# A gated cross-attention, latent self-attention and mixture-of-experts block: values weighed in two halves, and new orders of work in the stages behind

**Profiler page.** The page is one execution under the profiler, slowest core; times in us unless marked ns, Lnnn a source line. Parts: engine busy times, 40 slices in busy tenths (PEclk is TensorE's granted clock), DMA queues, the critical chain, the costliest instruction groups (busy, mean ns, idle before and its releaser), DMA issues.

```text
span 1332.9 us, 23925 instructions
## 1 busy us (share of the span) xinstructions
PE 1165.2 (87%) x6640; PEld 742.4 (56%) x6641; DVE 910.2 (68%) x2075; ACT 686.0 (51%) x1531; POOL 328.9 (25%) x549
## 2 busy tenths in 40 slices
PE   3899999999999999988899988998888679999980
PEld 2344545455454545443566656665667567888860
DVE  4777777777877687753667868886754556666655
ACT  2166666565656565646556655666543224444430
POOL 1001001010101010033233447541442503444440
PEclk9599999999999999989999999999988789999995
DMA  4313332322323232222024235424556322333329
GB/s 111 81 26 72 65 89 64 76 63 62 78 64 88 64 88 60 65 63 80 16 103 135 79 119 181 146 87 133 190 196 207 111 64 65 103 98 100 99 78 376
DMA packets 68822, 134.82 MB, mean 101 GB/s; under 512 B 13216, under 2 KB 37152, under 8 KB 68768
## 3 DMA queue, kind: packets, MB, share of 16 engines
q1 hardware_dynamic: 61088, 112.05, 29.7%
q0 software_dynamic: 6528, 17.90, 3.7%
q10 hardware_dynamic: 1152, 4.19, 0.8%
HBM read 61.16 MB, written 40.98 MB: 77 GB/s over the span
## 4 chain that ended last, share of the span: by engine, by line
PE 66%; DVE 16%; issue 7%; DMA 5%; ACT 3%; SPq 2%; POOL 1%; DVEq 0%; ACTq 0%; POOLq 0%
PE at_ps_s L632 11%; PE at_ps_o L655 8%; PE at_ps_s L1947 8%; PE at_ps_t L643 6%; DVE xa_row_max L516 6%; PE at_ps_t L1232 3%; PE at_ps_m L1263 2%; PE at_ps_m L1934 2%; PE at_ps_m L1196 2%; PE at_ps_m L612 2%; PE at_ps_m L1208 2%; PE at_ps_o L1246 2%; PE at_ps_m L579 2%; PE at_ps_m L1900 2%; DMA mo_xT<-x_moe_scratch 2%
## 5 line engine op out<-in xcount | busy, mean ns | idle before, releaser
L516 DVE TENSOR_REDUCE xa_row_max<-at_ps_s 128x1 f32<-128x512 f32 x512 | 329.4, 684 | 145.9 <-PE at_ps_s L632 144.8
L412 ACT ACTIVATE xa_probs<-at_ps_t 128x512 f32<-128x512 f32 x512 | 285.1, 596 | 187.3 <-PE at_ps_t L643 186.3
L632 PE MATMUL at_ps_s<-xa_k_slab,xa_q_slab 96*128 96x512 f32 x512 | 249.3, 493 | 19.4 <-DMA xa_q_slab<-xa_q_lo 8.7
L643 PE MATMUL at_ps_t<-xa_q_slab,xa_k_slab 100*128 100x512 f32 x512 | 211.7, 417 | 0.4 <-ACT xa_probs L412 0.4
L632 PEld LDWEIGHTS at_ps_s<-xa_k_slab,xa_q_slab 96*128 96x128 f32 x512 | 100.6, 197 | 184.2 <-DVE xa_row_max L516 150.7
L655 PE MATMUL at_ps_o<-xa_probs,xa_v_aug 128*32 128x512 f32 x1024 | 137.4, 608 | 1.0 <-ACT xa_probs L412 0.9
L333 POOL TENSOR_TENSOR xa_tick<-xa_tick 128x1 f32<-128x1 f32 x40 | 7.7, 192 | 452.7 <-PE at_ps_o L655 373.4
L643 PEld LDWEIGHTS at_ps_t<-xa_q_slab,xa_k_slab 100*128 100x128 f32 x512 | 97.8, 192 | 24.2 <-ACT xa_probs L412 11.8
L1755 ACT ACTIVATE mo_s_act<-at_ps_s 128x256 f32<-128x256 f32 x72 | 27.6, 383 | 106.7 <-PE at_ps_s L1947 106.7
L1232 PEld LDWEIGHTS at_ps_t<-xa_ident,sa_probs 128*128 128x128 f32 x512 | 60.8, 147 | 32.4 <-issue 25.5
L941 POOL TENSOR_TENSOR sa_tick<-sa_tick 128x1 f32<-128x1 f32 x90 | 17.8, 203 | 238.7 <-ACT mo_w_hi L1718 96.5
(11 more groups left out here) (217 smaller groups left out, 2437.5 us busy)
## 6 DMA issues: line engine op xcount, KB each, us to landing
mo_x_tiles<-rows_x_scratch SPq DMA_DIRECT2D x72, 129.0 KB, 2.1
xa_k_slab<-xa_k_hi SPq DMA_DIRECT2D x128, 64.0 KB, 2.4
xa_q_slab<-xa_q_hi SPq DMA_DIRECT2D x64, 128.0 KB, 2.4
ro_x_rows<-sa_xn SPq DMA_DIRECT2D x16, 512.0 KB, 4.1
mo_y_in<-rows_y_scratch SPq DMA_DIRECT2D x16, 512.0 KB, 8.7
mo_stage<-in_w13T SPq DMA_DIRECT2D x9, 512.0 KB, 8.3
xa_xt<-in_x SPq DMA_DIRECT2D x8, 512.0 KB, 3.4
xa_k_slab<-xa_k_lo SPq DMA_DIRECT2D x64, 64.0 KB, 2.3
```

What stands on the lines that cost most here:

```text
L412: act.activation(probs[:, i % 8, :], ps_t[:, i % T_BANKS, :], ACT.Exp, scale=DK ** -0.5).then_inc(exp_done, 1)
L516: dve.tensor_reduce(row_max[:, par, t, c:c + 1], ps_s[:, i % S_BANKS, :], AX.X, ALU.max).then_inc(max_done, 1)
L632: pe.matmul(ps_s[:, i % S_BANKS, :], q_slab[0:96, 2 * p + c // 2, t * P:(t + 1) * P], k_slab[0:96, HP * p + c, :], start=True, stop=True). ...
L643: pe.matmul(ps_t[:, i % T_BANKS, :], k_slab[0:100, HP * p + h, c * P:(c + 1) * P], q_slab[0:100, 2 * p + h // 2, :], start=True, stop=True ...
```

**Timings so far.**

| | us |
|---|---|
| median of 3 runs | 1332.83 |
| the profiled execution | 1334.75 |
| its span in the trace | 1332.9 |
| TensorE matmul busy (PE) | 1165.2 (87%) |
| VectorE busy (DVE) | 910.2 (68%) |
| ScalarE busy (ACT) | 686.0 (51%) |
| PE busy in 150 to 550 us (cross attention) | 384.5 of 400 |
| PE busy in 700 to 950 us (self attention) | 226.2 of 250 |
| PE busy in 950 to 1100 us (shared expert) | 115.6 of 150 |

**Reference program.**

```python
x = x + tanh(g_xattn) * xattn(layernorm(x), ctx, ctx)     # 16 heads of 16, 512 keys, context width 128
x = x + tanh(g_ffn) * ffn(layernorm(x))

# xattn: softmax(q k^T / 4) v per head, then Wo
# ffn:
nx  = rmsnorm(X) * g1
Q, Kc, Vc = nx @ Wq.T, nx @ Wkc.T, nx @ Wvc.T              # 4 heads of 64 share one key and one value head
X   = X + softmax(Q Kc^T / 8) Vc @ Wo.T
xf  = rmsnorm(X) * g2
topw, topi = top_k(softmax(xf @ Wr.T + bias), 2)           # 2 of 8 experts
X   = X + swiglu(xf; shared) + sum(softmax(topw) * swiglu(xf; expert topi))
```

**Modification.** It has four parts.

1. In cross attention the values of a key tile are weighed in two calls of 256 queries each: the first half after the score pair `h == 1`, the second after `h == 3`. Each half is four matmuls, as the whole was. The completion is signalled by the second half.
2. In self attention VectorE adds the residual (`add_res`) straight after the row maxima of units 2 and 3, ahead of the copy of the turned probabilities and the division; the logits are taken between the two row maxima of unit 0.
3. The weights of an expert are loaded at the end of the body before the one that uses them, and ScalarE rounds their four pieces in units 0 to 3, formerly 1, 2, 4 and 6.
4. Behind self attention, SyncE issues the loads of the shared expert's blocks 3, 6 and 7 earlier: 3 ahead of the last weights, 6 and 7 ahead of the wait for the scatter.

```diff
-A_AT, PV_AT = 1, 1
+A_AT, PV_AT = 1, (1, 3)
...
-        def weigh_values(b, k, first=False):
+        def weigh_values(b, k, half, first=False):
...
+            if half == 0:
+                pe.wait_ge(exp_done, 64 * b + HP * k + HP)
+                if p == 0:
+                    pe.wait_ge(v_ready, QT * b + c + 1)
+                if c == 0 and not (first and p == 0):
+                    pe.wait_ge(o_copied, 4 * b + p)
+            q = slice(half * T // 2, (half + 1) * T // 2)
             for j in range(HP):
-                mm = pe.matmul(ps_o[32 * j:32 * j + 32, :], v_aug[:, c, HP * p + j, :],
-                               probs[:, (HP * k + j) % 8, :], start=(c == 0), stop=(c == QT - 1),
+                mm = pe.matmul(ps_o[32 * j:32 * j + 32, q], v_aug[:, c, HP * p + j, :],
+                               probs[:, (HP * k + j) % 8, q], start=(c == 0 and half == 0), stop=(c == QT - 1),
                                skip_group_check=True)
-            mm.then_inc(pv_done, 1)
+            if half == 1:
+                mm.then_inc(pv_done, 1)
...
-                    if h == PV_AT and k > 0:
-                        weigh_values(b, k - 1, first)
-                    elif h == PV_AT and not first:
-                        weigh_values(b - 1, 15)
+                    if h in PV_AT and k > 0:
+                        weigh_values(b, k - 1, PV_AT.index(h), first)
+                    elif h in PV_AT and not first:
+                        weigh_values(b - 1, 15, PV_AT.index(h))
...
             if lo < 0:
-                experts["w_free"](sp, b - 1, 0)
                 load_res(b - 1)
-                experts["load_w"](sp, b - 1, 0)
...
+            if lo < 0 < hi:
+                experts["w_free"](sp, b, 0)
+                experts["load_w"](sp, b, 0)
...
-                if u in (1, 2, 4, 6) and lo < 0:
-                    experts["w_high"](act, b - 1, 0, (1, 2, 4, 6).index(u))
+                if u < 4 and lo < 0:
+                    experts["w_high"](act, b - 1, 0, u)
...
             for a in range(2):
+                if a == 1 and u == 0 and lo < -1:
+                    dve.wait_ge(logits_done, b - 1)
+                    route["take_logits"](dve, b - 2, ps_m)
...
-                    maxima(b, u)
-                if u == 0 and lo < -1:
-                    dve.wait_ge(logits_done, b - 1)
-                    route["take_logits"](dve, b - 2, ps_m)
+                    maxima(b, u, lo)
+                if u in (2, 3) and lo < 0:
+                    add_res(b - 1, u - 2)
...
-                if u in (2, 3) and lo < 0:
-                    add_res(b - 1, u - 2)
...
+        load_x(sp, 3)
         w_free(sp, N_W - 1, 0)
         load_w(sp, N_W - 1, 0)
         store_base(B - 1)
-        load_x(sp, 3)
...
         load_x(sp, 5)
+        load_x(sp, 6)
+        load_x(sp, 7)
         sp.wait_ge(*route["scattered"])
...
         load_base(5, B)
-        load_x(sp, 6)
-        load_x(sp, 7)
```

More of the change, by code:

```diff
@@ L695, in tensor @@
         body(B - 1, last=True)
-        weigh_values(B - 1, 15)
+        for half in range(2):
+            weigh_values(B - 1, 15, half)
         tail["tensor"] = task
@@ L925, in join @@
             cross["all_stored"](sp)
+            experts["load_w"](sp, 0, 0)
         store_xf(0)
@@ L1094, in normalize, with maxima @@
                                   ALU.subtract, ALU.mult).then_inc(xn_ready, 1)
-        def maxima(b, u):
+        def maxima(b, u, lo):
             g, v = unit(b, u, 2), (u + 2) % UNITS
             for a in range(2):
+                if a == 1 and u == 0 and lo < -1:
+                    dve.wait_ge(logits_done, b - 1)
+                    route["take_logits"](dve, b - 2, ps_m)
                 dve.wait_ge(s_ready, 2 * g + a + 1)
```

**After the run.** The kernel now needs 2.4% less time.

The changed kernel takes 1299.79 us (median of 4 runs, 1295.82 to 1303.94) where the kernel before takes 1332.68 us (4 runs, 1327.9 to 1334.43): a ratio of 0.9759, 95% interval 0.9719 to 0.9799, or 33 us less. The profiled execution has a span of 1298.1 us.

What follows compares the result with a forecast made beforehand. The prediction took TensorE to bound all three stretches, so only its idle time or added work counts. Cross attention -2, self attention -17 and shared expert -11 us summed to 1333 - 30 = 1303 us, range 1286 to 1326.

Steps and rivals of the forecast that it cites:

- Self attention, forecast -17 us: Self attention: TensorE's waits of 12.9 and 6.9 us for the residual addition nearly all fall away, a little returns: -17 us.
- Shared expert, forecast -11 us: Shared expert: ScalarE's wait up to 11.3 us for an activation block and TensorE's 12.1 us behind it; earlier loads: -11 us.
- Cross attention, forecast -2 us: Cross attention: quiet tiles, tiles filling existing waits and tiles that pay nearly cancel: -2 us over eight sequences, within 15 either way.
- The price of a quiet key tile: Cross attention, key tile without side task: two halves of 1.70 us take 3.40 us instead of 3.55, 0.15 us won.
- The sum's 1.80 us: Cross attention, quiet key tile: the two score pairs behind a weighing block end 1.80 us after its start.
- The price of a paying step: Cross attention, tiles with projections: TensorE has no wait for maxima, and the second half adds about 0.33 us of switching.
- the third kind: Cross attention: three or four tiles where the half fills an existing wait for a maximum or a copy; no size each.
- strongest way to slower: Cross attention: no tile hides the second block, 128 x 0.33 = 42 us against 20 won elsewhere, 1355 us; chance of slower 0.09.
- its own two terms: Behind cross attention: self attention's residual addition, -17 us, and the shared expert's earlier block loads, -11 us.

**Why the prediction was right in its main lines, and wrong about cross attention.**

The main cause of the measured 33 us is the order of work behind cross attention. With all new orders and the values weighed in one block, the kernel took 1288.39 us, a ratio of 0.9695; the split into halves alone took 1344.68 us, a ratio of 1.0118. Together they make 1299.79 us. Two of these orders, tried alone, brought most of it: the residual addition moved forward on VectorE took off 21 us, and the earlier block loads 10 us.

**Self attention, forecast -17 us.** The prediction read two waits of TensorE, 12.9 and 6.9 us, for a residual addition that stood last in VectorE's work of its unit, and expected nearly all of them to fall away. That was right, and too small: the stage became 26.3 us shorter (290.5 to 264.2). With this addition moved and nothing else changed the kernel lost 21 us, and a body of the loop 4.00 us (44.57 to 40.57). The rows were read over part of the stage; over all of it these waits were 14.5 and 7.7 us, and almost nothing came back. The other two orders on this stage, early weights and early logits, were given no time, and were worth about 7.5 us of the span: 620.8 us behind cross attention without them, 613.3 with them (4.8 us by the medians).

**Shared expert, forecast -11 us.** The term was the wait of 12.1 us behind the load of an activation block that SyncE had put behind the scatter. The wait went (2.8 us is now the longest of its kind), and with only these loads moved the stretch shrank by 15.9 us, with the whole change by 19.3. In idle time of TensorE the term came out near, 12.5 us less, but that the size fits is in part luck: the next wait, for a product that VectorE computes behind the tables, grew from 2.0 to 6.8 us, and other waits fell, one of 3.9 us for ScalarE's `sa_moeT` among them. What the term left out is the clock: for the same matmuls TensorE was busy 79.0 us at a mean granted clock of 0.82 before, and 72.2 us at 0.91 after. Time in which TensorE stood still was paid twice.

**Cross attention, forecast -2 us: this step failed.** A sequence is 16 steps, one key tile of one pack of heads each, and the prediction halved the block of weighed values in all of them. The price of a quiet key tile, one without projections, was exact: 3.40 us, as the sum said, and with the halves only in six such steps of each sequence the kernel was faster (ratio 0.9960). (The sum's 1.80 us runs to the start of the last score tile and not to its end; as all its terms run from start to start, that changes nothing.) Wrong was the balance of the tiles. The roundings of the row maxima, one for each four of the 16 steps of a sequence, show it. The kernel before, ScalarE's timeline, from step 7 of one sequence to step 7 of the next:

```profile
307.99 0.59 ACT L402 ACTIVATE xa_m_hi<-at_ps_m 4x512 fp32r<-4x512 f32 x1 [1.64 <-PE at_ps_m L594]
...
324.13 0.59 ACT L402 ACTIVATE xa_m_hi<-at_ps_m 4x512 fp32r<-4x512 f32 x1 [0.66 <-PE at_ps_m L594]
...
339.58 0.59 ACT L402 ACTIVATE xa_m_hi<-at_ps_m 4x512 fp32r<-4x512 f32 x1 [0.26 <-PE at_ps_m L594]
...
357.34 0.59 ACT L402 ACTIVATE xa_m_hi<-at_ps_m 4x512 fp32r<-4x512 f32 x1
...
379.08 0.59 ACT L402 ACTIVATE xa_m_hi<-at_ps_m 4x512 fp32r<-4x512 f32 x1 [1.64 <-PE at_ps_m L594]
```

The changed kernel, the same view:

```profile
314.25 0.59 ACT L402 ACTIVATE xa_m_hi<-at_ps_m 4x512 fp32r<-4x512 f32 x1 [2.40 <-PE at_ps_m L594]
...
330.01 0.59 ACT L402 ACTIVATE xa_m_hi<-at_ps_m 4x512 fp32r<-4x512 f32 x1 [0.66 <-PE at_ps_m L594]
...
344.88 0.59 ACT L402 ACTIVATE xa_m_hi<-at_ps_m 4x512 fp32r<-4x512 f32 x1
...
362.90 0.58 ACT L402 ACTIVATE xa_m_hi<-at_ps_m 4x512 fp32r<-4x512 f32 x1
...
385.81 0.59 ACT L402 ACTIVATE xa_m_hi<-at_ps_m 4x512 fp32r<-4x512 f32 x1 [2.40 <-PE at_ps_m L594]
```

Steps 8 to 11 went from 16.14 to 15.76 us and steps 12 to 15 from 15.45 to 14.87: these eight, six of them quiet, win 0.96 us a sequence. Steps 0 to 3 went from 17.76 to 18.02 and steps 4 to 7, where projections fill TensorE and VectorE has its pauses already, from 21.74 to 22.91: these pay 1.43 us, 0.29 us for each of the last four. The balance of a sequence is +0.47 us where the prediction's -2 us made it -0.25. The price of a paying step held (0.29 us, forecast 0.33). What failed is the third kind, three or four tiles in which the half was to fill an existing wait: with six tiles that win 0.15 us and five or six that pay 0.33, the sum needed some 1.0 to 1.3 us a sequence from them, a price for which no row was given. Outside the six quiet steps and steps 4 to 7, the other six steps together lost about 0.2 us.

The six sequences of the loop (94.3 to 521.3 us before, 98.1 to 528.9 after) are 3.8 us longer in all: 0.47 us in each of the last four and about 1 us in each of the first two.

The 0.3 us is what a block costs besides its columns: 0.33 us from a score tile to the block behind it (324.90 to 325.23) against 0.24 us from one score tile to the next (324.66 to 324.90), 0.33 instead of 0.24 again in the first pair behind it, and 0.14 us in the block (0.57 us for 256 queries, 1.00 us for 512, so 0.43 for the columns of a half). The block uses four groups of 32 columns between tiles of 128. The Trainium skill, "TensorEngine Tiling (Array Packing)", section "Key Properties", says that a change of the tiling mode drains TensorE. The gaps of 0.33 instead of 0.24 us agree with that; that the drain makes them is not shown.

Cross attention ends 10.8 us later in all, and the rest lies at the two ends of the stage, which the prediction had not looked at: about 3.8 us up to step 7 of the first sequence (4.6 in the stretch shown below, less 0.8 by which its first rounding came earlier) and 3.1 us from step 7 of the seventh to the end. In the last sequence the steps from 8 on have no row maxima to wait for, and there the halves only cost: 1.8 us more from its step 7 to the end of the stage. And in the first and in the last sequence TensorE's clock was lower for longer. The stretch in the first sequence between two roundings, before, in busy time by engine with the granted clock third from last:

```profile
60.00:76.00 16.00, 15.00 (x68) 7.65 (x68) 13.18 (x29) 10.46 (x20) 1.43 (x3) 0.89 0.01 2
```

and in the changed kernel:

```profile
59.00:80.00 21.00, 19.39 (x94) 10.05 (x93) 13.61 (x30) 10.82 (x20) 1.43 (x3) 0.72 0.01 2
```

From rounding to rounding it took 16.3 us before (59.59 to 75.86) and 20.8 us after (58.84 to 79.67), 4.6 us more. With the split alone the same stretch took only 0.6 us more than before, so this part is not a fixed price of the split. There the last sequence paid instead: 3.8 us more up to its step 7, at a lower clock, where the changed kernel paid 1.2.

The forecast in all, 1303 us with 1286 to 1326, held because two gains were sized too small by about 9 and 8 us and one cost was missed by 13. That the sum came out within 4 us of the measured time is luck: these errors cancelled. Its strongest way to slower, 1355 us, set 42 us of cost against 20 us won elsewhere; with the 28 us of its own two terms it would be 1347.

**What to carry to other kernels.**

A wait of the bounding engine that a trace shows in each body for one operation of another engine, which is ready earlier and only stands late in that engine's order, can be taken nearly at face value: 22 us of such waits gave 21 us. Look first at what stands next in the other engine's order, though: a wait of 12.1 us for a load went, and the next wait, for a product behind VectorE's tables, grew by 4.8 us. Splitting a block to give another engine a pause pays only in the steps where the bounding engine waits for that engine; count these steps one by one, the first and last sequences too, and split only there (1327.94 us against 1331.85, where splitting everywhere took 1344.68 against 1329.36). Where TensorE's granted clock is low behind its waits, removing them gives back more than the waits: with the block loads alone moved, 10.3 us of idle time and 5.6 us of busy time for the same matmuls.

**What the runs showed of the hardware that was not expected.**

In the last sequence of cross attention TensorE stands still for some 5 us for a transfer, and its clock is at the lower of its two levels, 1.2 GHz, when it goes on. In the kernel before the wait was 4.69 us, the granted clock 0.50 from 574 to 578 us, and back at full speed from 580 us:

```profile
580.00:594.90 14.90, 14.72 (x77) 8.76 (x77) 10.62 (x25) 8.29 (x17) 4.64 (x17) 1.00 0.00 1
```

With the split alone, behind a wait of 5.60 us, the stretch that does about the same work:

```profile
585.00:605.20 20.20, 20.13 (x110) 11.34 (x103) 11.97 (x28) 9.07 (x17) 5.65 (x17) 0.77 0.01 2
```

TensorE is busy almost without a gap in both (14.72 of 14.90 us, 20.13 of 20.20 us), and still runs part of the second stretch at half speed, 0.50 from 585 to 592 us; in the changed kernel the same stretch had a mean clock of 0.89, with all orders but no split 1.00, and with the halves only in quiet steps 1.00. In the first sequence the fall came behind a wait of 1.61 us for VectorE, in the changed kernel's timeline:

```profile
61.99 0.64 PE L657 MATMUL at_ps_o<-xa_probs,xa_v_aug 128*32 128x256 f32 x8
...
64.24 0.79 PE L632 MATMUL at_ps_s<-xa_k_slab,xa_q_slab 96*128 96x512 f32 x1 [1.61 <-DVE xa_row_max L516]
64.83 0.63 PE L643 MATMUL at_ps_t<-xa_q_slab,xa_k_slab 100*128 100x512 f32 x1
```

A score tile behind the gap shows 0.63 us, one ahead of it 0.40. By their starts, score tiles followed each other every 0.43 us there and every 0.23 us at full speed. The Trainium skill, "Perfetto Trace Analysis", section "Tensor Engine Instruction (MATMUL, LD_WEIGHTS)", says that the end of a matmul is computed and not observed. So it is the starts that decide here. With only the residual addition moved, TensorE waited 1.22 us at this place and the granted clock stayed at 1.00.

Whether the halves themselves keep the clock down longer, or the moment or the length of the wait does, these runs don't settle. In the last sequence TensorE ran about 4 to 6 us at 1.2 GHz behind the wait in the six traces that weigh whole blocks there, and about 9 and 14 us in the two that weigh halves; but these two also had the longest waits, 5.6 us against 4.2 to 5.2.
